# Narrower bands of keys in the windowed attention of a fused block: 192 keys per head where there were 256 columns

### Which function is being tuned?

```python
h = layernorm(x) * (1 + ca) + sa
x = x + ga * linear_attention(h)
h = layernorm(x) * (1 + cb) + sb
for l in range(2):
    h_ = shift_token(h)                       # the second half of the features comes from the token before
    q, k, v = split(h_ @ wqkv[l], 3)          # 8 heads of 64
    q, k = rotary_xpos(l2norm(q) * qs, l2norm(k) * ksc)
    sim = einsum('bhwid,bhwjd->bhwij', 8 * q, [k of the block before, k of the block])   # 128 x 256
    sim = where((i < j) | (i > j + 128) | (j == -1), -max, sim)
    h = h + (softmax(sim) @ v) @ wo[l]
    a, g = split((layernorm(shift_token(h)) * lg + lb) @ w1[l] + b1[l], 2)
    h = h + (a * gelu(g)) @ w2[l] + b2[l]
x = x + gb * h
```

### What was edited?

The tile's queries are seen as two halves of 64. A query of the first half sees keys only in three units of 64 (the two of the block before and the first of its own), and one of the second half in the three units one further on. The two middle units are common to both halves, and each half has one unit more of its own. So a head has 192 columns: 128 common and 64 own. Scores are made as one product of 128 queries and 128 keys, and two of 64 queries and 64 keys. For two heads the 384 columns are turned as three blocks: one common block of each head and one block that holds the own units of both. The value product takes one product of 128 keys for a head and two of 64 keys. Since the own units of two heads stand on different partitions, half of the values is wanted on the other half of the partitions, too, and two DMAs per tile (cross) copy them there; the ring of values is also laid out with blocks that are shifted by 64. The output of the value product now has two banks (o0, o1), and two steps (weigh0, weigh1) stand for four; its copy and the subtraction behind it are each in two instructions. Mask, exponential, multiplication by the reciprocal and copies of the turned blocks go over 192 columns per head. A step fill puts 25 small products of zeros into banks that a later product overwrites, ahead of waits at the start and near the end; in narrow and widen the wait stands behind the claim of the bank. The load of the second tile of x is issued earlier, the mask is loaded in eight pieces rather than one, and the ring of values is cleared as a whole. All lists of steps (ORDER) and the table of banks are new.

```diff
+FILLERS = {("a_project", 0): 4, ("a_project_v", 0): 3, ("a_project", 1): 4, ("a_project_v", 1): 2, ("f_widen0", 7): 6, ("narrow0", 14): 6}
...
-        probs, turned = (sb(name, [P, PAIRS * 4 * WINDOW]) for name in ("probs", "turned"))
-        pr, pT = ([whole[:, k * 4 * WINDOW:(k + 1) * 4 * WINDOW].rearrange("p (a t) -> p a t", a=4) for k in range(PAIRS)]
-                  for whole in (probs, turned))
+        probs, turned = (sb(name, [P, PAIRS * 2 * BAND]) for name in ("probs", "turned"))
+        pr = [probs[:, k * 2 * BAND:(k + 1) * 2 * BAND].rearrange("p (e t) -> p e t", e=2) for k in range(PAIRS)]
+        pT = [turned[:, k * 2 * BAND:(k + 1) * 2 * BAND].rearrange("p (a t) -> p a t", a=3) for k in range(PAIRS)]
         qk = several(2, "qk", [P, INNER])
         sums, clamped, rnorm = several(2, "sums", [P, LH]), several(2, "clamped", [P, LH]), several(2, "rnorm", [P, LH])
         kring = sb("kring", [P, PAIRS, KEYS + 1, P])
         vring = sb("vring", [P, 3, INNER])
+        vcross = sb("vcross", [P, 2, 2, P])
...
+            load_x(1)
             load(WA[:, :, 0:2 * D], wa_chunks[:, :, 0:2 * D], first_loaded)
             load(BA[:], broadcast(ba), bias_loaded)
             load(WA[:, :, 2 * D:3 * D], wa_chunks[:, :, 2 * D:3 * D], then_loaded)
-            load_x(1)
...
+            def cross(tile):
+                after(sp, done["keep_v"], tile)
+                after_last(sp, tile, 1, WEIGH, weighed)
+                low, high = vring[:, tile.n % 3], vring[:, (tile.n + 1) % 3]
+                for to, src, k in ((slice(0, UNIT), low[UNIT:P], 0), (slice(UNIT, P), high[0:UNIT], 1)):
+                    sp.dma_start(vcross[to, tile.n % 2], src.rearrange("p (g k t) -> p g k t", g=2, k=2)[:, :, k]).then_inc(v_crossed, 16)
...
+            def fill(step, tile, key):
+                for k in range(FILLERS.get((step, tile.n), 0)):
+                    nc.tensor.matmul(held(tile, key)[:, 0:P], ZERO[:], ZERO[:], start=True, stop=True)
...
+                first = key_slot(tile) * P
                 for g in range(2):
                     for k in range(2):
-                        for part in range(P // ROWS):
+                        keys = [kring[e * LD:(e + 1) * LD, 2 * g + k].rearrange("p o t -> p (o t)") for e in range(2)]
+                        for e in range(2):
+                            rows = slice(e * LD, (e + 1) * LD)
+                            mm = nc.tensor.matmul(held(tile, f"sim{2 * g + e}")[:, 2 * k * P:(2 * k + 1) * P], qT[rows, 2 * g + k],
+                                                  keys[e][:, first + UNIT:first + BAND], start=True, stop=True)
+                        for half in range(2):
                             for e in range(2):
-                                rows = slice(e * LD, (e + 1) * LD)
-                                queries = slice(part * ROWS, (part + 1) * ROWS)
-                                first = key_slot(tile) * P + part * ROWS
-                                keys = kring[rows, 2 * g + k].rearrange("p o t -> p (o t)")[:, first:first + P + ROWS]
-                                at = k * 2 * WINDOW + part * ROWS
-                                mm = nc.tensor.matmul(held(tile, f"sim{2 * g + e}")[queries, at:at + P + ROWS], qT[rows, 2 * g + k, queries],
-                                                      keys, start=True, stop=True)
+                                rows, queries = slice(e * LD, (e + 1) * LD), slice(half * UNIT, (half + 1) * UNIT)
+                                at = first + half * BAND
+                                mm = nc.tensor.matmul(held(tile, f"sim{2 * g + e}")[queries, P + k * UNIT:P + (k + 1) * UNIT], qT[rows, 2 * g + k, queries],
+                                                      keys[e][:, at:at + UNIT], start=True, stop=True)
...
-                turn(tile, f"p{p}", [pr[p][:, a] for a in range(4)]).then_inc(filled[f"p{p}"], 1)
-            def weigh(p, tile):
-                first = f"weigh{p}" == FIRST_WEIGH[tile.n]
+                turn(tile, f"p{p}", [probs[:, at:at + P] for at in (2 * p * BAND + P, 2 * p * BAND, 2 * p * BAND + 2 * P)]).then_inc(filled[f"p{p}"], 1)
+            def weigh(g, tile):
+                first = f"weigh{g}" == FIRST_WEIGH[tile.n]
                 if first:
-                    claim(pe, tile, "o")
-                after(pe, done[f"keep_p{p}"], tile)
+                    for k in range(2):
+                        claim(pe, tile, f"o{k}")
+                    pe.wait_ge(v_crossed, 32 * (tile.n + 1))
+                for p in (2 * g, 2 * g + 1):
+                    after(pe, done[f"keep_p{p}"], tile)
                 after(pe, done["keep_v"], tile)
-                for kb in range(2):
-                    slot = (tile.n + 2 + kb) % 3
+                def to(p, k):
+                    at = (p + k) % 2
+                    return held(tile, f"o{k}")[at * LD:(at + 1) * LD, g * P:(g + 1) * P]
+                for p in (2 * g, 2 * g + 1):
                     for k, h in enumerate(heads_of(p)):
-                        mm = nc.tensor.matmul(held(tile, "o")[k * LD:(k + 1) * LD, p * P:(p + 1) * P], vring[:, slot, h * LD:(h + 1) * LD],
-                                              pT[p][:, 2 * k + kb], start=(first and kb == 0), stop=(kb == 1), skip_group_check=True)
-                mm.then_inc(done[f"weigh{p}"], 1)
+                        nc.tensor.matmul(to(p, k), vring[:, tile.n % 3, h * LD:(h + 1) * LD], pT[p][:, 1 + k], start=first, stop=False,
+                                         skip_group_check=True)
+                for half in range(2):
+                    for p in (2 * g, 2 * g + 1):
+                        for k, h in enumerate(heads_of(p)):
+                            rows, queries = slice(k * LD, (k + 1) * LD), slice(half * UNIT, (half + 1) * UNIT)
+                            if k == half:
+                                values_of = vcross[rows, (tile.n + 1 + half) % 2, h // PAIRS, h % 2 * LD:(h % 2 + 1) * LD]
+                            else:
+                                values_of = vring[rows, (tile.n + (2, 1)[half]) % 3, h * LD:(h + 1) * LD]
+                            mm = nc.tensor.matmul(to(p, k)[:, queries], values_of, pT[p][rows, 0, queries], start=False,
+                                                  stop=(half == 1), skip_group_check=True)
+                mm.then_inc(done[f"weigh{g}"], 1)
...
+                    if g == 0 and m == 0:
+                        fill("f_widen0", pair, key)
+                    after(pe, done["f_low"], pair)
...
-                copy(vring[:, tile.n % 3], held(tile, "v")[:]).then_inc(done["keep_v"], 1)
+                after_last(act, tile, 2, WEIGH, weighed)
+                copy(vring[0:UNIT, (tile.n + 1) % 3], held(tile, "v")[UNIT:P])
+                copy(vring[UNIT:P, tile.n % 3], held(tile, "v")[0:UNIT]).then_inc(done["keep_v"], 1)
...
-                    rows = flat(pr[b][:, 2 * k:2 * k + 2])
+                    rows = pr[b][:, k]
...
-                copy(flat(oT[0]), held(tile, "o")[:]).then_inc(done["keep_o"], 1)
+                for k in range(2):
+                    ins = copy(flat(oT[0][:, k * HALF_PAIRS:(k + 1) * HALF_PAIRS]), held(tile, f"o{k}")[:, 0:HALF_PAIRS * P])
+                ins.then_inc(done["keep_o"], 1)
...
-                seen = MASK[:, 2:0:-1] if tile.t == 0 else MASK[:, 0:2]
+                seen = MASK[:, 1 if tile.t == 0 else 0]
                 for k, h in enumerate(heads_of(b)):
-                    ins = V.tensor_tensor_reduce(pr[b][:, 2 * k:2 * k + 2],
-                                                 held(tile, f"sim{b}")[:, k * 2 * WINDOW:(k + 1) * 2 * WINDOW].rearrange("p (a t) -> p a t", a=2),
-                                                 seen, -1.0, LARGE, ALU.add, ALU.min, negmax[:, h:h + 1])
...
-                high, low = (part.rearrange("p a t -> p (a t)") for part in oT)
-                V.tensor_tensor(low, held(tile, "o")[:], high.bitcast(F32), ALU.subtract).then_inc(done["keep_o_low"], 1)
+                for k in range(2):
+                    high, low = (part[:, k * HALF_PAIRS:(k + 1) * HALF_PAIRS].rearrange("p a t -> p (a t)") for part in oT)
+                    ins = V.tensor_tensor(low, held(tile, f"o{k}")[:, 0:HALF_PAIRS * P], high.bitcast(F32), ALU.subtract)
+                ins.then_inc(done["keep_o_low"], 1)
...
-                probs = pr[b].rearrange("p (e b) t -> p e (b t)", e=2)
-                G.tensor_tensor(probs, probs, share_of[:, h:h + 3:2].unsqueeze(2).to_broadcast((P, 2, 2 * WINDOW)), ALU.mult).then_inc(done[f"share{b}"], 1)
+                G.tensor_tensor(pr[b][:], pr[b][:], share_of[:, h:h + 3:2].unsqueeze(2).to_broadcast((P, 2, BAND)), ALU.mult).then_inc(done[f"share{b}"], 1)
```

More of the change, by code:

```diff
@@ L39 @@
 PAIRS = LH // 2
+HALF_PAIRS = PAIRS // 2
 HID = 682
@@ L44 @@
 WINDOW = 128
+UNIT = WINDOW // 2
+BAND = 3 * UNIT
 KEYS = 3
@@ L178 @@
```

(107 more changed lines are left out.)

### Where does the old version spend its time?

How to read it: one execution, slowest core, us unless ns; L and a number is a source line. 1 busy time by engine, 2 the same in 40 slices (tenths; PEclk the granted TensorE clock), 3 DMA queues, 4 the chain that set the end, 5 groups by cost and what they waited for, 6 DMA issues and landing times.

```text
span 407.0 us, 10492 instructions; the slowest of 8 cores (402.6 to 407.0 us)
## 1 busy us (share of the span) xinstructions
PE 386.9 (95%) x4042; PEld 319.9 (79%) x4042; DVE 312.2 (77%) x997; ACT 275.8 (68%) x704; POOL 289.5 (71%) x293
## 2 busy tenths in 40 slices
PE   8598799999999999999999999999999999999796
PEld 4254566777877788798889889888889889889795
DVE  3449899999999987888967557898778988774525
ACT  1323265597876774988798676977687887985523
POOL 4106667899898674999758737899999889392560
PEclk9679899999999999999999999999999999999989
DMA  7971110221002000220110201200200000001001
GB/s 140 248 201 60 53 52 2 54 69 47 26 10 74 8 2 2 77 93 9 56 57 2 60 10 68 71 2 10 80 2 6 8 2 2 22 8 35 22 0 53
DMA packets 15667, 18.35 MB, mean 45 GB/s; under 512 B 4072, under 2 KB 11776, under 8 KB 15360
## 3 DMA queue, kind: packets, MB, share of 16 engines
q1 hardware_dynamic: 15616, 17.67, 15.9%
HBM read 15.57 MB, written 1.05 MB: 41 GB/s over the span
## 4 chain that ended last, share of the span: by engine, by line
PE 71%; DVE 14%; DMA 4%; ACT 4%; issue 2%; SPq 2%; POOL 1%; DVEq 0%; ACTq 0%; POOLq 0%
PE bank L597 18%; PE bank L604 11%; PE bank L804 11%; PE bank L817 7%; PE bank L780 7%; PE bank L763 4%; PE bank L589 4%; DMA X<-in_x 3%; PE bank L682 2%; DVE sm L1152 2%; PE bank L699 2%; DVE hid_low L1298 1%; DMA xs<-X 1%; PE bank L633 1%; SPq L489 1%
## 5 line engine op out<-in xcount | busy, mean ns | idle before, releaser
L1407 POOL TENSOR_TENSOR probs<-probs,share_of 128x512 f32<-128x512 f32 x64 | 66.0, 1043 | 23.6 <-DVE share_of L1246 23.4
L965 ACT ACTIVATE probs<-probs,negmax 128x256 f32<-128x256 f32 x128 | 63.6, 501 | 5.1 <-DVE negmax L1236 5.0
L1394 POOL TENSOR_TENSOR rnorm<-clamped,HALF 128x8 f32<-128x8 f32 x32 | 54.2, 1696 | 9.4 <-DVE clamped L1223 9.2
L804 PE MATMUL bank<-zT_high,W_high 128*128 128x256 f32 x176 | 51.1, 291 | 0.0
L804 PE MATMUL bank<-zT_low,W_high 128*128 128x256 f32 x176 | 49.9, 283 | 0.0
L804 PE MATMUL bank<-zT_high,W_low 128*128 128x256 f32 x176 | 49.8, 283 | 0.0
L1236 DVE CUSTOM_DVE_ANT_0 probs<-bank,MASK 128x256 f32<-128x256 f32 x112 | 41.6, 419 | 4.3 <-issue 4.0
L597 PE MATMUL bank<-WKQV_high,xT_high 128*128 128x512 f32 x96 | 41.6, 433 | 0.0
L780 PE MATMUL bank<-turned,vring 128*64 128x128 f32 x512 | 37.7, 281 | 0.4 <-DVE turned L1254 0.3
L597 PE MATMUL bank<-WKQV_high,xT_low 128*128 128x512 f32 x96 | 37.9, 394 | 0.0
L597 PE MATMUL bank<-WKQV_low,xT_high 128*128 128x512 f32 x96 | 37.9, 394 | 0.0
(11 more groups left out here) (174 smaller groups left out, 1172.1 us busy)
## 6 DMA issues: line engine op xcount, KB each, us to landing
staged<-in_w SPq DMA_DIRECT2D x6, 640.0 KB
staged<-in_wqkv SPq DMA_DIRECT2D x6, 512.0 KB
ROT<-in_rotary SPq DMA_DIRECT2D x2, 1024.0 KB, 9.7
X<-in_x SPq DMA_DIRECT2D x8, 128.0 KB, 8.0
staged<-in_wo SPq DMA_DIRECT2D x8, 128.0 KB
out_x<-X SPq DMA_DIRECT2D x8, 128.0 KB, 2.0
xs<-X SPq DMA_DIRECT2D x16, 56.0 KB, 1.9
WA<-in_waT SPq DMA_DIRECT2D x1, 512.0 KB, 7.6
```

Of the source, the lines that this page charges most:

```text
L804: mm = nc.tensor.matmul(held(pair, key)[:, k * 2 * P:(k + 1) * 2 * P], W1[a][:, c, at:at + P], zT[b][:, c], start=(c == 0 and i == 0), sto ...
L965: ins = nc.scalar.activation(rows, rows, ACT.Exp, scale=-1.0, bias=negmax[:, h:h + 1], accum_out=den[:, h:h + 1])
L1394: G.tensor_tensor(rnorm[q][:], clamped[q][:], HALF[:].to_broadcast((P, LH)), ALU.pow).then_inc(done[f"root_{key}"], 1)
L1407: G.tensor_tensor(probs, probs, share_of[:, h:h + 3:2].unsqueeze(2).to_broadcast((P, 2, 2 * WINDOW)), ALU.mult).then_inc(done[f"share{b}"], 1)
```

### How long did it take before?

| | before |
|---|---|
| time, median of three runs | 407.53 us |
| the profiled execution's own time | 408.8 us |
| span of the profiled core (slowest; the others from 402.6) | 407.0 us |
| PE busy | 386.9 us (95%), 4042 matmuls |
| DVE busy | 312.2 us (77%) |
| POOL busy | 289.5 us (71%) |
| ACT busy | 275.8 us (68%) |
| share of PE in the chain that ended last | 71% |

### What happened to the run time?

Change in run time: +2.8%.

The changed kernel takes 419.32 us (median of four runs, 418.5 to 420.0) against 407.74 us for the kernel before in the same comparison: 2.85% slower, ratio 1.0285 (95% interval 1.0268 to 1.0303). The prediction was 396 us, and faster.

A forecast was written before the change was run, and what follows sets the result against it. TensorE was taken to bound the kernel: turns saving 9.4 us and value products 5, less 5 for scores, gave 9 to 10 us less; with small gains at start and end, the forecast was 396 us, range 388 to 404.

The forecast's parts named there:

- The scores: Score products in the attention: 768 columns a tile against 640, a fifth more than 21.1 us, taken as 5 us more.
- TensorE's work: Attention's matmuls, TensorE busy 49.92 of 50 us between 300 and 350 us: their change moves the end nearly one for one.
- The turns: Turns of the probabilities in the attention: 256 at 0.147 us each, one in four goes, saving 9.4 us.
- The value products: Value products in the attention: 768 columns a tile against 1,024, but 24 instructions against 16; 5 us saved.
- The other engines: Mask, exponential, multiplication and copies: up to 16 us less each on GpSimd and ScalarE, none on the path where TensorE is full.
- The start and the products of zeros: Start and end of the kernel: earlier x and the fillers may give 1 to 2 us, fillers at the end up to 1.
- The way by which it was to come out slower: Attention: half products' weights load no faster, 8 us; value-crossing DMA holds 16 tiles 0.5 us each; about 412 us, slower 0.08.

### Why was the prediction wrong?

**The main cause.** The new score products change between two shapes on the array, 64 rows by 128 columns and 64 by 64, so that a tile has eight short blocks, and each block begins at a cost of 0.16 to 0.20 us. The step grew from 1.25 to 2.78 us a tile, and TensorE's time on all scores from 21.1 to 45.7 us. With the same products ordered by shape (two blocks a tile instead of eight) the step took 1.71 us and the kernel 404.5 us, against 419.3 us as made. The kernel before with only its scores put in the new form took 431.0 us, 22.7 us more than without it. What happens at a beginning is seen in the records: a new shape starts some 0.21 us after the last 64x128 product of the old one where products of that shape follow every 0.11 us, and its second group is late again, by 0.10 us for 64x128 and 0.05 us for 64x64, since the loads of a new shape start only with its first products. The Trainium skill, in "TensorEngine Tiling (Array Packing)" under "Tiling Modes", says that a change of tiling mode, other than one of tile, drains TensorE; the traces agree, for the first product of the next shape starts 0.10 to 0.11 us later than a further step of the old one would. The Trainium skill, in "TensorE: Matmul & The Clock Gate" under "LDWEIGHTS (loading the stationary operand)", says that the load's time goes with columns and not with rows, at columns / 1.2 ns. By that estimate 128 columns cost 107 ns and 64 cost 53. Here the weight loads of 64x128 last 184 ns and those of 64x64 131: the difference of 53 ns agrees, while each record is 77 to 78 ns longer than the estimate. Twice the rows, 128x128, last 191 ns, so rows count for little.

**The scores, said to cost 5 us more.** This is the step that failed. It went by columns alone (768 against 640, a fifth more) and took for granted that TensorE packs any sequence of small products as the old kernel's did. But the old step was 32 products of a single shape. Measured: 24.6 us more. With two blocks a tile it is 16 x (1.71 - 1.25) = 7.4 us more, so even then the column count was a little low.

**TensorE's work, said to move the end nearly one for one.** Right. The change as made has 12.9 us more of TensorE and takes 11.6 us more; ordering its scores by shape took away 18.2 us of TensorE and 14.8 us of time; the new scores put into the kernel before added 25.2 and 22.7 us.

**The turns, said to save 9.4 us at 0.147 us each.** Right in kind: busy time fell from 37.6 to 29.7 us, 7.9, which is 1.5 less than said. The price was a little high, since a turn inside a run adds 0.11 us (four take 0.44 us in the chain of waits), while the 0.147 is busy time over their number and also holds the overlapping tail of each run of turns.

**The value products, said to save 5 us.** Right in size: 37.7 to 33.2 us, 4.5 saved of the 9.4 that columns alone would give. They, too, change shape, four times a tile (0.59 us for eight records and 0.39 for the sixteen half ones), and next to the old step where it stood in one piece (1.97 us) they gain nothing: twice 0.98 is 1.96. The saving is against the places where the old one stood in four pieces of 0.59 us.

**The other engines, said to be off the path.** Right: VectorE and GpSimd lost 12.6 and 11.5 us of work, and the end followed TensorE. Of up to 16 us each that GpSimd's multiplication and ScalarE's exponential were to shrink by, 12.6 and 6.8 came; that ScalarE as a whole gained 2 us, by value copies in two parts, was not foreseen.

**The start and the products of zeros, said to give 1 to 3 us.** Not borne out as far as tested. The start did get warmer (granted clock 0.83 to 0.93 in the first 50 us), but without the zeros the kernel took 418.5 us against 419.3, no difference within the intervals. What the earlier load of x gives was not tested by itself.

**What remains with the scores in order.** Ordered by shape, the kernel takes 404.5 us, which is faster than before but still just above the range of 388 to 404. TensorE's busy time is then 381.6 us, 5.3 below the kernel before, where 9 to 10 us were said. The scores' 7.5 us (28.6 against 21.1) in place of 5 and the turns' 8 in place of 9.4 are most of that gap, and a gain from the warmer start can't be told.

**The way by which it was to come out slower, priced at 412 us.** It named half products whose weights load no faster, at 8 us more for score and value products together, and 8 us of waits on the DMA that crosses the values. The weights of half the columns do load faster (131 ns against 184), and what cost was the beginning of each block. Score and value products cost 20.1 us together (24.6 less 4.5), and the waits of TensorE's matmuls on that DMA were real but 2.0 us in all. The chance of 0.08 for slower was much too small. It rested on a term priced by columns, for a shape of which the trace of before held no row.

### What carries over to other kernels?

On a TensorE that is 95% busy, count the changes of tile shape and not only the columns. Each block of one shape cost 0.16 to 0.20 us to begin here, where a further step inside it cost 0.06 or 0.11 us. So small products are to be ordered by shape. Price a form that the trace doesn't hold by a bound, not by scaling the nearest row. Take the cost of one more instruction from the distance of starts inside a run: a turn adds 0.11 us there, where busy time over their number says 0.147. An order of loops that looks free (all full products first, then all half ones) turned a 2.85% loss into a 0.9% gain.

### What did the runs show of the hardware?

- Two products of 64 rows and 128 columns run side by side, and their weight loads are hidden, but only behind others of the same shape: 0.11 us a step in a block of eight steps, while a block of two steps took 0.42 us.
- Beginning a block cost about 0.20 us for 64x128 and 0.16 us for 64x64, by blocks of two lengths each. Of that, 0.10 and 0.05 us is a second step that comes late behind the block's first loads (0.21 and 0.107 us behind the first step, in place of 0.112 and 0.058), and 0.10 and 0.11 us stands before the first product of the next shape. It was the same whether the next shape wrote the same PSUM banks or others.
- One shape with many short products wasn't fast either: 64 products, half of them of 128 columns and half of 64, took 1.82 us a tile, many of their records starting one by one at 0.017 us, where 24 larger ones in two ordered shapes took 1.71.
